# All cross-attention scores on 32-row tiles, half as wide block keys, and an order of work given piece by piece

## The chip, the cores and the metric

One core of one Trainium2 chip. The metric is the device time of one execution in microseconds (us). TensorE (PE) multiplies, its weight loads are listed as PEld, VectorE is DVE, ScalarE ACT, GpSimd POOL, and SyncE (SP) issues the transfers (DMA).

## What is computed

Four sequences x of 512 rows and 256 columns pass through two transformer blocks, all in fp32 accuracy. Layer 0 is cross-attention to 64 context rows (16 heads of 16 columns) and an MLP with exact GELU. Layer 1 is self-attention over the 512 rows, a second cross-attention to the same context, and a gated MLP; its weights are first rounded to 256 levels between the smallest and the largest entry of each matrix.

```
# layer 0
q, k, v = LN(x) @ Wq, LN(ctx) @ Wkv
x = x + softmax(q k' / 4) v @ Wproj + bproj
x = x + gelu(LN(x) @ W1 + b1) @ W2 + b2
# layer 1, every weight W replaced by fake_quant(W)
x = x + softmax(q1 k1' / 4) v1 @ o1 + o1_b        # self-attention on LN(x)
x = x + softmax(q2 k2' / 4) v2 @ o2 + o2_b        # cross-attention to ctx
h, g = split(LN(x) @ ff1 + ff1_b)
x = x + (h * gelu(g)) @ ff2 + ff2_b
```

## The kernel before

The work is cut into tasks, each named by engine, step and batch b (0 to 3): `xa` is the cross-attention of layer 0, `sa` the self-attention and `xb` the cross-attention of layer 1; `mlp0` and `down0`, and `gate`, `mlp1` and `down1`, are the two MLPs in eight slices of 128 hidden columns each. `graph()` (from line 118 on) writes all tasks down with an occupancy, a latency, what they depend on, which of the eight PSUM banks they claim and free, and which shared buffers they take and give. `order()` (L356) then plays the graph through once while the program is built: again and again it takes the ready task with the lowest rank, which is its possible start, less a share of the chain behind it, plus a shift `PUSH`; the shifts stand in the table `SHIFT` (L484), one number for each kind of task and batch. Where PE would stand idle by the plan for over 0.59 us, a task `warm` is put in: matmuls of the identity on itself (L1112), whose result nobody uses. The order that comes out is fixed: each engine runs its own list (`mine`, L584), and semaphores hold the dependences. Costs in the plan are estimates of the author's; a change of tile shape on PE costs nothing in it.

Every matmul of the fp32 products is split into high and low parts (fp32r, three passes, or two where the weight is an integer). PE uses five tile shapes: the whole array (projections, MLPs, transposes); 64-row tiles, two at a time (self-attention scores, `max:sa` L1199 and `exp:sa` L1241; and the cross-attention scores for the maxima, L1214); 32-row tiles, four at a time (the cross-attention scores for the exponentials, L1256 and L1260); 32-column tiles, four at a time (self-attention values, L1279); and tiles of 64 rows and 32 columns, eight at a time (cross-attention values, L1294).

Cross-attention of an instance and batch goes like this. Two projections `q:xa:m` (m = 0, 1; eight heads each) are split into high and low parts (`ql`, L1598 and L1600). POOL makes the block keys `kcb` (L1066): the 64 keys of each head beside each other, 4 heads x 64 = 256 columns, multiplied with a 0/1 `mask` (L1513) so that a row of the array only meets the keys of its own head. Then PE computes the scores once for the maxima: a task `max:xa:m:t2` (L1203 to L1217) covers 256 of the 512 rows with 12 matmuls of 64 rows and 256 columns into one pair of banks. DVE reduces that pair to 16 maxima per row (L1612), four such reductions for an instance and batch. The negated maxima are split, transposed on PE (L1230) and copied by ACT (L1462); PE computes the scores a second time, transposed and with the maxima added (L1256, L1260), ACT takes exponentials (L1478) in pairs of banks, PE multiplies with the values (L1294), and `out1` to `out3` transpose, normalise and project.

Self-attention has the same steps, with 32 maxima tasks (L1199; DVE L1607), 32 exponentials tasks (L1241; ACT L1478) and 16 value tasks (L1279) for each batch. Its parts go through DRAM and back (SP) to be stacked. DVE also takes the extremes of the weights of layer 1 (`stats`), and ACT changes its function table (L1478 for exponentials; L1500 and L1503 for the GELUs) whenever it goes from one kind to the other.

## Time and profile before

| what | us |
|---|---|
| three runs | 659.8, 660.96, 664.13 |
| their median | 660.96 |
| the profiled execution, its own time | 659.68 |
| its span, first to last instruction | 656.8 |
| PE, DVE, ACT, POOL busy | 618.5, 494.2, 393.8, 168.9 |

Busy time is the union of an engine's instructions. Matmuls overlap, so a matmul's own duration is longer than its distance to the next one; what a piece of PE's work costs is read from where the next piece starts. The granted clock of TensorE is given as a share of 2.4 GHz; 0.5 is 1.2 GHz.

### The profile page before, as it was taken

How to read it: one execution, taken by the hardware profiler on the slowest of the kernel's cores; microseconds unless marked ns; L12 is line 12 of the kernel's file. 1: busy time of each engine (PE TensorE's matmuls, PEld its weight loads, DVE VectorE, ACT ScalarE, POOL GpSimd, SP SyncE). 2: the span in 40 equal slices, each digit the busy share in tenths (PEclk: the TensorE clock that was granted, in tenths of full speed). 3: DMA queues.
4: the chain of work that ended last, by engine and by line, in shares of the span. 5: the costliest groups of instructions: out<-in, count | busy, mean ns of one | idle time of the engine just before them, and what ended most of it. 6: DMA issues, size and time to landing. Idle time of an engine off the chain costs nothing.

```text
span 656.8 us, 12058 instructions
## 1 busy us (share of the span) xinstructions
PE 618.5 (94%) x4444; PEld 432.0 (66%) x4444; DVE 494.2 (75%) x894; ACT 393.8 (60%) x543; POOL 168.9 (26%) x196
## 2 busy tenths in 40 slices
PE   6899999899999998889889899999999989999997
PEld 6778789789876662345333345788877434787886
DVE  5999966956677978897987855667779893685754
ACT  2774754676637446758565689764643688538452
POOL 4813257643202000015890012122300020112200
PEclk7999999999999998989998999999999999999999
DMA  7331000000472238402830000000185100000000
GB/s 248 118 103 49 8 1 9 7 2 11 148 195 48 99 111 240 131 8 97 205 88 3 4 4 1 1 1 1 37 239 146 34 4 3 1 1 1 1 33 32
DMA packets 21376, 40.68 MB, mean 62 GB/s; under 512 B 2656, under 2 KB 8448, under 8 KB 21056
## 3 DMA queue, kind: packets, MB, share of 16 engines
q1 hardware_dynamic: 21320, 39.91, 20.9%
q8 instruction: 37, 0.61, 0.4%
q14 instruction: 19, 0.16, 0.1%
HBM read 24.93 MB, written 14.97 MB: 61 GB/s over the span
## 4 chain that ended last, share of the span: by engine, by line
PE 75%; DVE 16%; issue 4%; ACT 2%; DMA 2%; SPq 1%; POOL 0%; DVEq 0%; ACTq 0%
PE banks L1094 28%; PE banks L1355 12%; DVE negmax L1607 8%; PE banks L1279 6%; PE banks L1112 5%; PE banks L1199 4%; PE banks L1241 4%; PE banks L1164 3%; PE banks L1305 3%; PE banks L1214 3%; PE banks L1294 2%; DMA raw1b<-in_w_dram 1%; PE banks L1256 1%; PE banks L1314 1%; DVE negmax L1612 1%
## 5 line engine op out<-in xcount | busy, mean ns | idle before, releaser
L1478 ACT ACTIVATE probs<-banks 128x1024 f32<-128x1024 f32 x160 | 155.2, 1025 | 50.3 <-PE banks L1241 42.2
L1607 DVE TENSOR_REDUCE negmax<-banks 128x2 f32<-128x1024 f32 x128 | 151.1, 1219 | 24.1 <-PE banks L1199 23.9
L1059 POOL TENSOR_TENSOR x<-x,rows 128x256 f32<-128x256 f32 x80 | 62.7, 817 | 66.7 <-DVE rowz L1574 66.7
L1038 POOL TENSOR_SCALAR vareps<-meanvar 128x4 f32<-128x4 f32 x20 | 5.2, 258 | 274.1 <-DVE meanvar L1566 273.6
L1279 PE MATMUL banks<-probs,vx 128*32 128x512 f32 x512 | 73.3, 648 | 0.1
L1688 DVE TENSOR_TENSOR hid_lo<-hid,hid_hi 128x512 fp32r<-128x512 f32 x64 | 45.9, 717 | 34.8 <-ACT hid_hi L1508 34.4
L1199 PE MATMUL banks<-k_stack,q_stack 48*128 48x512 f32 x256 | 58.5, 477 | 9.0 <-DVE negmax L1607 5.1
L1241 PEld LDWEIGHTS banks<-q_stack,k_stack 50*128 50x128 f32 x256 | 24.2, 191 | 59.5 <-issue 57.8
L1241 PE MATMUL banks<-q_stack,k_stack 50*128 50x512 f32 x256 | 56.0, 478 | 6.3 <-ACT probs L1478 3.3
L1508 ACT CAST hid_hi<-hid 128x512 fp32r<-128x512 f32 x64 | 39.7, 620 | 30.1 <-DVE hid L1681 29.2
L1094 PE MATMUL banks<-hiT,wn_b 128*128 128x512 f32 x128 | 51.3, 401 | 0.1
L1199 PEld LDWEIGHTS banks<-k_stack,q_stack 48*128 48x128 f32 x256 | 24.7, 189 | 40.3 <-issue 36.2
L1094 PE MATMUL banks<-loT,wn_b 128*128 128x512 f32 x128 | 50.5, 395 | 0.0
L1112 PE MATMUL banks<-ident 128*128 128x128 f32 x320 | 47.9, 299 | 1.5 <-POOL ident L1026 1.5
L1500 ACT ACTIVATE hid<-banks,vec 128x512 f32<-128x512 f32 x32 | 22.0, 689 | 43.3 <-PE banks L1094 43.2
L1112 PEld LDWEIGHTS banks<-ident 128*128 128x128 f32 x320 | 43.2, 210 | 6.8 <-issue 4.4
L1612 DVE TENSOR_REDUCE negmax<-banks 128x16 f32<-128x1024 f32 x32 | 37.6, 1216 | 10.7 <-PE banks L1214 10.5
L1409 ACT ACTIVATE full_t<-banks,vec 128x512 f32<-128x512 f32 x40 | 30.5, 775 | 17.7 <-PE banks L1164 17.6
L1355 PE MATMUL banks<-w_mlp_hi,hid_hi 128*128 128x256 f32 x128 | 37.4, 293 | 0.9 <-ACT probs L1478 0.9
L1580 DVE TENSOR_TENSOR loT<-full_t,hiT 128x512 fp32r<-128x512 f32 x40 | 30.6, 789 | 9.7 <-ACT hiT L1415 9.6
L1574 DVE TENSOR_SCALAR rowz<-x,meanvar,rstd 128x256 f32<-128x256 f32 x80 | 30.4, 444 | 8.1 <-POOL rstd L1041 6.4
L1503 ACT ACTIVATE hid<-banks,vec,qs 128x512 f32<-128x512 f32 x32 | 24.9, 777 | 19.0 <-PE banks L1094 19.0
(186 smaller groups left out, 1402.8 us busy)
## 6 DMA issues: line engine op xcount, KB each, us to landing
q_stack<-q_sa SPq DMA_DIRECT2D x32, 192.0 KB, 4.4
k_stack<-k_sa SPq DMA_DIRECT2D x32, 192.0 KB, 4.4
k_sa<-k_parts SPq DMA_DIRECT2D x8, 512.0 KB, 3.2
q_sa<-qx_rows SPq DMA_DIRECT2D x8, 512.0 KB, 3.1
raw1b<-in_w_dram SPq DMA_DIRECT2D x6, 512.0 KB, 4.6
x<-in_x_dram SPq DMA_DIRECT2D x4, 512.0 KB, 7.2
raw<-in_w_dram SPq DMA_DIRECT2D x2, 1024.0 KB, 9.8
raw1a<-in_w_dram SPq DMA_DIRECT2D x8, 256.0 KB, 2.8
```

The lines of the kernel that those rows point to most:

```text
L1059: nc.gpsimd.tensor_tensor(xs[b][:, t, :], xs[b][:, t, :], rows[:, r, :], ALU.add).then_inc(S(f"biased{b}"), 1)
L1094: last = nc.tensor.matmul(out_, lhs, rhs, start=(i == 0), stop=(i == len(pairs) - 1))
L1112: nc.tensor.matmul(o[:, 0:128], ident[:], ident[:], start=True, stop=True)
L1199: mm = nc.tensor.matmul(o[:, par, :], q_stack[b % 2][r:r + 3 * HD, hp, t * 128:t * 128 + 128], k_stack[b % 2][r:r + 3 * HD, hp, :], start= ...
L1241: mm = nc.tensor.matmul(o[:, par, :], k_stack[b % 2][r:r + 3 * HD + 2, hp, kt * 128:kt * 128 + 128], q_stack[b % 2][r:r + 3 * HD + 2, hp, ...
L1279: mm = nc.tensor.matmul(bank(pv)[VW * j:VW * j + VW, :], vx[b % 2][:, kt, h * VS:h * VS + VW], probs[:, (first + j) % NP, :], start=(kt == ...
L1355: mm = nc.tensor.matmul(o, a_, w_, start=(m == 0 and i == 0 and t % 2 == 0), stop=(m == M - 1 and i == len(ps_) - 1), skip_group_check=True)
L1478: nc.scalar.activation(probs[:, first % NP:first % NP + 2, :], o, ACT.Exp, scale=SCALE).then_inc(release((st, b)), 1)
L1508: nc.scalar.copy(hid_hi[:, m % 2, :], hid[work(LNS[int(name[-1])][-1], b)][:, m % 2, :]).then_inc(S("hid_hi"), 1)
L1607: nc.vector.tensor_reduce(negmax[b][:, t, c:c + 3:2], o, AX.X, ALU.max, negate=True).then_inc(release((st, b)), 1)
L1612: nc.vector.tensor_reduce(negmax[b][:, 2 * t2:2 * t2 + 2, :].rearrange("p i (r c) -> p r i c", r=2)[:, :, :, 4 * m:4 * m + 4], o.rearrange ...
L1688: nc.vector.tensor_tensor(hid_lo[w][:, m % 2, :], hid[w][:, m % 2, :], hid_hi[:, m % 2, :], ALU.subtract).then_inc(S("hid_lo"), 1)
```

## The change

Three things change. The scores for the maxima of cross-attention go on 32-row tiles like those for the exponentials: the block keys have 2 heads x 64 = 128 columns, and one task for each m (in place of two) issues 48 matmuls of 32 rows and 128 columns, four at a time, into two pairs of banks; both pairs become full in its last round. DVE's reductions stay four of 128 x 1024. POOL's multiplications are half as wide. The plan knows tile shapes (`tiling`), charges 0.19 us for a change of shape, and its costs of score and value tasks are new. And the order is no longer found from ranks: `PLACE` gives every single piece a number, and `order` takes the ready task with the lowest number; where two lists of PE differ, single pieces have moved within a batch's stage or into the neighbouring one. The fillers are put in by the same rule as before. The table `PLACE` (some 560 lines) is cut here to the lines that the text speaks of.

```diff
@@ -85,6 +85,17 @@
         self.tasks[key][2] += deps


+def tiling(st):
+
+    name, *rest = st.split(":")
+    if name in ("max", "exp"):
+        return "rows64" if rest[0] == "sa" else "rows32" if name == "max" else "rows32"
+    if name == "val":
+        return "cols32" if rest[0] == "sa" else "rows64 cols32"
+    return "whole"
+
+
+RETILE, PAIR, VAL = 0.19, 0.235, 0.88
 PE_LAT, ACT_LAT, DVE_LAT, POOL_LAT = 0.2, 0.2, 0.15, 0.2
 LOAD, SWITCH = 0.2, 1.3
 MM, MH, TR = 0.235, 0.12, 0.112
@@ -168,7 +179,7 @@
         add(ACT_, f"ck:{inst}", b, 0.3, ACT_LAT, [(PE, f"ck:{inst}", b)] + free_ +
             ([(POOL_, f"ck:{users[i - 1][0]}", users[i - 1][1])] if i else []))
         add(DVE_, f"ck:{inst}", b, 0.3, DVE_LAT, [(ACT_, f"ck:{inst}", b)], free=[(f"ck:{inst}", b)])
-        add(POOL_, f"ck:{inst}", b, 2.4, POOL_LAT, [(DVE_, f"ck:{inst}", b)])
+        add(POOL_, f"ck:{inst}", b, 1.3, POOL_LAT, [(DVE_, f"ck:{inst}", b)])
         add(ACT_, f"cv:{inst}", b, 0.45, ACT_LAT, [(PE, f"cv:{inst}", b)] + free_, free=[(f"cv:{inst}", b)])

     add(SP_, "rows:0", 0, 0.3, 3.0, [(POOL_, "lb:a1", b) for b in range(B)])
@@ -194,7 +205,7 @@
         w = {"xa": "proj", "sa": "o1", "xb": "o2"}[inst]
         for t in range(T):
             st = f"out1:{inst}:{t}"
-            add(PE, st, b, 4 * TR, PE_LAT, last + ([(PE, f"out1:{inst}:0", b)] if t else []), claim=[(st, b)], take=take if t == 0 else [],
+            add(PE, st, b, 4 * TR, PE_LAT, last + ([(PE, f"out1:{inst}:{t - 1}", b)] if t else []), claim=[(st, b)], take=take if t == 0 else [],
                 give=["arena"] if inst != "sa" and t == T - 1 else [])
             add(DVE_, st, b, 0.62, DVE_LAT, [(PE, st, b)] + ([(DVE_, f"out1:{inst}:0", b)] if t else []),
                 free=[(st, b)])
@@ -236,7 +247,7 @@
                 for t in range(T):
                     st = f"max:sa:{hp}:{t}"
                     m, h2 = hp // 4, hp % 4 // 2
-                    add(PE, st, b, 0.33, PE_LAT, [(SP_, f"qr:sa:{m}:{h2}", b), (SP_, f"kr:sa:{m}:{h2}", b)],
+                    add(PE, st, b, PAIR, PE_LAT, [(SP_, f"qr:sa:{m}:{h2}", b), (SP_, f"kr:sa:{m}:{h2}", b)],
                         claim=[(st, b, 0), (st, b, 1)])
                     add(DVE_, st, b, WIDE_MAX, DVE_LAT, [(PE, st, b)], free=[(st, b, 0), (st, b, 1)])
             add(DVE_, f"neg:sa:{qd}", b, 0.35, DVE_LAT, [(DVE_, f"max:sa:{hp}:{t}", b) for hp in (2 * qd, 2 * qd + 1)
@@ -259,7 +270,7 @@
                     free=[(st, b, 0), (st, b, 1)], take=["probs"] * 2)
                 previous = (PE, st, b)
             st = f"val:sa:{qd}:{kt}"
-            add(PE, st, b, 0.95, PE_LAT,
+            add(PE, st, b, VAL, PE_LAT,
                 [(ACT_, *previous[1:])] + ([(PE, "val:sa:%d:%d" % units[i - 1], b)] if i else
                                            [(ACT_, f"v:sa:{t2}", b) for t2 in range(2)]),
                 claim=[("pv", "sa", b, qd)] if kt == 0 else [], give=["probs"] * 4 + (["arena"] if i == 15 else []))
@@ -277,11 +288,11 @@
             add(DVE_, f"ql:{inst}:{m}", b, 0.66, DVE_LAT, [(ACT_, st, b)] + ([(DVE_, f"ql:{inst}:0", b)] if m else []),
                 free=[(st, b)])
         for m in range(F):
-            for t2 in range(2):
-                st = f"max:{inst}:{m}:{t2}"
-                add(PE, st, b, 0.8, PE_LAT, [(DVE_, f"ql:{inst}:{m}", b), (POOL_, f"ck:{inst}", b)],
-                    claim=[(st, b, 0), (st, b, 1)])
-                add(DVE_, st, b, WIDE_MAX, DVE_LAT, [(PE, st, b)], free=[(st, b, 0), (st, b, 1)])
+            both = [f"max:{inst}:{m}:{r}" for r in range(2)]
+            step = add(PE, both[0], b, 1.29, PE_LAT, [(DVE_, f"ql:{inst}:{m}", b), (POOL_, f"ck:{inst}", b)],
+                       claim=[(st, b, i) for st in both for i in range(2)])
+            for st in both:
+                add(DVE_, st, b, WIDE_MAX, DVE_LAT, [step], free=[(st, b, 0), (st, b, 1)])
         st = f"neg:{inst}"
         add(DVE_, st, b, 0.6, DVE_LAT, [(DVE_, f"max:{inst}:{m}:{t2}", b) for m in range(F) for t2 in range(2)], take=["neghl"])
         add(PE, st, b, 4 * TR, PE_LAT, [(DVE_, st, b)], claim=[(st, b)], give=["neghl"])
@@ -289,14 +300,14 @@
         previous = None
         for m in range(F):
             both = [f"exp:{inst}:{u}:0:0" for u in (2 * m, 2 * m + 1)]
-            step = add(PE, both[0], b, 1.1, PE_LAT, [(ACT_, f"neg:{inst}", b)] + ([(PE, f"exp:{inst}:0:0:0", b)] if m else []),
+            step = add(PE, both[0], b, 0.95, PE_LAT, [(ACT_, f"neg:{inst}", b)] + ([(PE, f"exp:{inst}:0:0:0", b)] if m else []),
                        claim=[(st, b, i) for st in both for i in range(2)], take=[] if m else ["arena"],
                        give=[("neg", inst, b, 0)] if m == F - 1 else [])
             for st in both:
                 previous = add(ACT_, st, b, WIDE_EXP, ACT_LAT, [step] + ([previous] if previous else
...
@@ -350,28 +361,15 @@

 CAPACITY = {"probs": range(NP), "parts": range(1), "neg": range(2), "work": range(3)}
 ONLY = {("work", "sa"): (0, 1), ("work", "xb"): (0, 1)}
-LEAN = 0.213
-
-
-def order(tasks):
+
+
+def order(tasks, place):

     after, missing = {k: [] for k in tasks}, {}
...
@@ -417,11 +415,11 @@

     while ready:
         best = None
-        for k, at in ready.items():
-            eng = k[0]
+        for k in sorted(ready, key=place.get):
+            eng, at = k[0], ready[k]
             occ, lat, deps, claim, free, take, give = tasks[k]
             lead = LOAD if eng == PE else 0.0
-            start = max(at + lead, engine[eng])
+            start = max(at + lead, engine[eng] + (RETILE if eng == PE and tiles != tiling(k[1]) else 0.0))
             for x_ in set(take):
                 kind, _, open_ = places(x_)
                 n = take.count(x_)
@@ -436,14 +434,15 @@
                 start, got = choose(claim, start)
                 if start is None:
                     continue
-            rank = (start - LEAN * (tail[k] / 100.0) + PUSH.get(k, 0.0), -tail[k])
-            if best is None or rank < best[0]:
-                best = (rank, start, k, got)
+            best = (start, k, got)
+            break
         assert best, ("stuck", list(ready), slots, bank_at)
-        _, start, k, got = best
+        start, k, got = best
         eng, st, b = k
         occ, lat, deps, claim, free, take, give = tasks[k]
         del ready[k]
+        if eng == PE:
+            tiles = tiling(st)
         if eng == ACT_:
             kind = "exp" if st.startswith("exp") else "gelu" if st.startswith(("mlp0", "gate")) else None
             if kind and kind != table:
@@ -480,105 +479,666 @@
     return [(e, st, b) for _, e, st, b in out], where, max(finish.values())


...
+PLACE = {
     "pe": {
...
+        ("exp:sa", 0): (680, 689, 693, 704, 718, 735, 744, 746, 751, 752, 758, 759, 769, 770, 782, 784, 787, 788,
...
+        ("mlp0", 2): (575, 579, 602, 607, 618, 641, 654, 671),
...
     "act": {
...
+        ("exp:sa", 0): (681, 690, 694, 712, 719, 736, 745, 747, 753, 754, 760, 761, 771, 772, 783, 785, 789, 790,
...
+        ("mlp0", 2): (576, 580, 603, 608, 619, 642, 655, 672),
...


 TASKS = graph()
-for _eng, _st, _b in TASKS:
-    _kind = ":".join(_x for _x in _st.split(":") if not _x.isdigit())
-    PUSH[_eng, _st, _b] = SHIFT[_eng].get(_kind, (0.0,) * B)[_b]
-ORDER, WHERE, END = order(TASKS)
+
+
+def places(tasks):
+
+    seen, place = {}, {}
+    for eng, st, b in tasks:
+        kind = ":".join(x_ for x_ in st.split(":") if not x_.isdigit())
+        n = seen.get((eng, kind, b), 0)
+        seen[eng, kind, b] = n + 1
+        place[eng, st, b] = PLACE[eng][kind, b][n]
+    return place
+
+
+ORDER, WHERE, END = order(TASKS, places(TASKS))


 def mine(eng):
@@ -690,7 +1250,7 @@
     q_at = top[0]
     q_stack = [new("q_stack0", [128, H // 2, R], F32R)]
     o_sa = [sb("o_sa0", [128, H // 2, R], F32, q_at)[0]]
-    kcb = [new(f"kcb{i}", [128, 2, 2, 4 * NK], F32R) for i in range(2)]
+    kcb = [new(f"kcb{i}", [128, 2, 2, 2 * NK], F32R) for i in range(2)]
     kc = new("kc", [128, 2, 2 * NK], F32R)
     vc = [new(f"vc{i}", [128, VN]) for i in range(2)]
     ctx_z = new("ctx_z", [128, C])
...
     picks = new("picks", [128, 4])
-    mask = new("mask", [128, 4])
+    mask = new("mask", [128, 2])
@@ -1066,8 +1626,8 @@
                         nc.gpsimd.tensor_tensor(
                             kcb[b % 2][:, :, hl, :].rearrange("p m (h k) -> p m h k", k=NK),
                             kc[:, hl, :].rearrange("p (m k) -> p m k", k=NK).unsqueeze(2).broadcast_to(
-                                [128, 2, 4, NK]).bitcast(F32),
-                            mask[:].unsqueeze(1).unsqueeze(3).broadcast_to([128, 2, 4, NK]),
+                                [128, 2, 2, NK]).bitcast(F32),
+                            mask[:].unsqueeze(1).unsqueeze(3).broadcast_to([128, 2, 2, NK]),
                             ALU.mult).then_inc(S("kcb_set"), 1)
                 elif name == "round":
                     i, a = ROUNDS[int(rest[0])]
@@ -1201,20 +1761,21 @@
                                               tile_position=(r, 0))
                     mm.then_inc(done((st, b)), 1)
                 elif name == "max":
-                    inst, m, t2 = rest[0], int(rest[1]), int(rest[2])
+                    inst, m = rest[0], int(rest[1])
                     qx = q_low[work(inst, b)][m]
                     drained(pe, (f"q:{inst}:{m}", b))
                     pe.wait_ge(S("kcb_set"), 2 * kc_count(inst, b))
-                    o = claim(pe, (st, b))
-                    for i in range(2):
-                        t = 2 * t2 + i
+                    pairs = [(f"max:{inst}:{m}:{r}", b) for r in range(2)]
+                    o = [claim(pe, key) for key in pairs]
+                    for t in range(T):
                         for n, (ql, kl) in enumerate(((0, 0), (1, 0), (0, 1))):
-                            for r in range(2):
-                                p_ = slice(64 * r, 64 * r + 64)
-                                mm = nc.tensor.matmul(o[:, r, i * 256:i * 256 + 256], qx[p_, ql, t * 128:t * 128 + 128],
+                            for g in range(4):
+                                p_, a_ = slice(32 * g, 32 * g + 32), t * 128
+                                mm = nc.tensor.matmul(o[g // 2][:, g % 2, a_:a_ + 128], qx[p_, ql, a_:a_ + 128],
                                                       kcb[b % 2][p_, m, kl, :], start=(n == 0), stop=(n == 2),
-                                                      tile_position=(64 * r, 0))
-                    mm.then_inc(done((st, b)), 1)
+                                                      tile_position=(32 * g, 0))
+                                if t == T - 1 and n == 2 and g % 2:
+                                    mm.then_inc(done(pairs[g // 2]), 1)
                 elif name == "neg" and rest[0] == "sa":
                     qd = int(rest[1])
                     pe.wait_ge(S("neg_cols"), negs_index[(st, b)] + 1)
@@ -1252,8 +1813,8 @@
                         o = [claim(pe, key) for key in pairs]
                         for n, (ql, kl) in enumerate(((0, 0), (1, 0), (0, 1))):
                             for g in range(4):
-                                p_, a_ = slice(32 * g, 32 * g + 32), g % 2 * 128
-                                nc.tensor.matmul(o[g // 2][:, g % 2, :], kcb[b % 2][p_, m, kl, a_:a_ + 128], qx[p_, ql, :],
+                                p_ = slice(32 * g, 32 * g + 32)
+                                nc.tensor.matmul(o[g // 2][:, g % 2, :], kcb[b % 2][p_, m, kl, :], qx[p_, ql, :],
                                                  start=(n == 0), stop=False, tile_position=(32 * g, 0))
                         for g in range(4):
                             p_ = slice(32 * g, 32 * g + 32)
@@ -1510,7 +2071,7 @@
         @block.vector
         def _(dve):
             dve.wait_ge(S("ident_ready"), 1)
-            nc.vector.tensor_reduce(mask[:], ident[:].rearrange("p (r h d) -> p h r d", r=2, h=4), AX.XY, ALU.add).then_inc(
+            nc.vector.tensor_reduce(mask[:], ident[:].rearrange("p (g h d) -> p h g d", g=4, h=2), AX.XY, ALU.add).then_inc(
                 S("mask_set"), 1)
             nc.vector.tensor_reduce(picks[:], ident[:].rearrange("p (g x l j) -> p j g x l", g=4, x=4, l=2)[:, :, :, 0, :],
                                     AX.XY, ALU.add).then_inc(S("picks_set"), 1)
@@ -1607,11 +2168,11 @@
                     nc.vector.tensor_reduce(negmax[b][:, t, c:c + 3:2], o, AX.X, ALU.max, negate=True).then_inc(
                         release((st, b)), 1)
                 elif name == "max":
-                    m, t2 = int(rest[1]), int(rest[2])
+                    m, r = int(rest[1]), int(rest[2])
                     o = filled(dve, (st, b))
                     nc.vector.tensor_reduce(
-                        negmax[b][:, 2 * t2:2 * t2 + 2, :].rearrange("p i (r c) -> p r i c", r=2)[:, :, :, 4 * m:4 * m + 4],
-                        o.rearrange("p r (i h k) -> p r i h k", i=2, k=NK), AX.X, ALU.max, negate=True).then_inc(
+                        negmax[b][:, :, 8 * r + 4 * m:8 * r + 4 * m + 4].rearrange("p t (i a) -> p i t a", i=2),
+                        o.rearrange("p i (t a k) -> p i t a k", t=T, k=NK), AX.X, ALU.max, negate=True).then_inc(
                         release((st, b)), 1)
                 elif name == "neg" and rest[0] == "sa":
```

## Rows read from the trace of the kernel before

**Rows 1.** The page: header, part 1, first line of the chain (part 4).

```profile
span 656.8 us, 12058 instructions
...
PE 618.5 (94%) x4444; PEld 432.0 (66%) x4444; DVE 494.2 (75%) x894; ACT 393.8 (60%) x543; POOL 168.9 (26%) x196
...
PE 75%; DVE 16%; issue 4%; ACT 2%; DMA 2%; SPq 1%; POOL 0%; DVEq 0%; ACTq 0%
```

**Rows 2.** Grouped lines, PE: shapes, count, busy us, mean ns, idle before.

```profile
L1112 PE MATMUL banks<-ident 128*128 128x128 f32 x320 | 47.9, 299 | 1.5 <-POOL ident L1026 1.5
```

**Rows 3.** The chain that ended last, pieces: start us, us, engine, count.

```profile
66.79 1.88 PE banks L1294 x32
...
84.48 1.41 PE banks L1355 x12
85.89 1.38 PE banks L1094 x6
...
231.45 1.61 PE banks L1355 x12
233.06 0.43 PE banks L1199 x2
...
432.65 1.75 PE banks L1305 x16
```

**Rows 4.** Stretches: length, then busy us of PE, PEld, DVE, ACT, POOL; clock.

```profile
80.00:160.00 80.00, 78.22 (x633) 68.25 (x632) 54.21 (x133) 45.84 (x73) 42.72 (x42) 1.00 0.02 5
200.00:400.00 200.00, 184.99 (x1108) 89.46 (x1105) 162.54 (x239) 130.80 (x162) 49.22 (x48) 0.95 0.29 82
```

**Rows 5.** PE's waits: us in total, times, longest.

```profile
PE banks L1199 <- DVE negmax L1607: 5.1, 7, 2.3
...
PE banks L1199 <- ACT probs L1478: 3.4, 7, 1.1
PE banks L1241 <- ACT probs L1478: 3.3, 5, 1.0
```

**Rows 6.** PE's timeline, 398 to 412 us: start, us, line, operands, count.

```profile
398.20 1.61 PE L1214 MATMUL banks<-kcb,qx_rows 64*128 64x256 f32 x24
399.75 1.09 PE L1164 MATMUL banks<-ident,rowz 128*128 128x128 f32 x8
...
402.30 0.40 PE L1241 MATMUL banks<-q_stack,k_stack 50*128 50x512 f32 x2
402.63 1.06 PE L1279 MATMUL banks<-probs,vx 128*32 128x512 f32 x8
...
410.73 0.97 PE L1256 MATMUL banks<-qx_rows,kcb 32*128 32x512 f32 x12
411.53 0.41 PE L1260 MATMUL banks<-negT,sel 32*128 32x512 f32 x4
411.93 0.98 PE L1214 MATMUL banks<-kcb,qx_rows 64*128 64x256 f32 x12
```

**Rows 7.** PE's timeline: first and last pieces of another shape than whole (322 changes).

```profile
27.41 1.33 PE L1214 MATMUL banks<-kcb,qx_rows 64*128 64x256 f32 x18 [2.09 <-DVE qx_rows L1598]
...
594.59 1.09 PE L1294 MATMUL banks<-probs,vc 64*32 64x512 f32 x16
```

**Rows 8.** PE's timeline at 419 us: the context's 64-column matmuls.

```profile
419.09 0.28 PE L1094 MATMUL banks<-ctx_hi,wn_a 96*128 96x64 f32 x1
419.20 0.28 PE L1094 MATMUL banks<-ctx_lo,wn_a 96*128 96x64 f32 x1
```

**Rows 9.** Grouped lines: cross-attention maxima on DVE, block keys on POOL.

```profile
L1066 POOL TENSOR_TENSOR kcb<-kc,mask 128x512 fp32r<-128x512 f32 x16 | 18.3, 1166 | 30.6 <-DVE kc L1551 30.6
...
L1612 DVE TENSOR_REDUCE negmax<-banks 128x16 f32<-128x1024 f32 x32 | 37.6, 1216 | 10.7 <-PE banks L1214 10.5
```

**Rows 10.** ACT's timeline at 213 us: a table load.

```profile
213.24 1.28 ACT L1500 ACT_TABLE_LOAD   x1
```

**Rows 11.** PE's timeline at 213 us.

```profile
213.36 0.51 PE L1199 MATMUL banks<-k_stack,q_stack 48*128 48x512 f32 x2 [1.11 <-ACT probs L1478]
```

More of the change, by code:

```diff
@@ L381, in order @@
     slots = {}
-    out, table = [], None
+    out, table, tiles = [], None, None
     def places(x_):
@@ L523 @@
[L523 to L527 removed]
+        ("ck:xa", 0): (35,),
+        ("ck:xa", 1): (103,),
@@ L567 @@
[L567 to L571 removed]
+        ("ctx0", 0): (0,),
+        ("ctxl:xa", 2): (95,),
```

547 lines of the change are left out of this document (485 added, 62 removed), and 170 rows, old and new, of tables (PLACE, SHIFT).

## The prediction

> **What bounds the kernel now.** I read the page first. Its header, its engine rows and its chain of waits show a span of 656.8 us in which PE is busy 94%, DVE 75% and ACT 60%, and a chain that is 75% PE and 16% DVE [rows 1]. The reader is to see that TensorE sets the time almost everywhere, and that DVE is second in line. PE's busy share is not all work, though: the grouped lines show 320 matmuls of the identity on itself that only fill idle time [rows 2]. At the 0.109 us of a transposition of that size (16 in 1.75 us [rows 3]) they are some 35 us.
>
> Next I read the table of stretches [rows 4]. From 80 to 160 us PE is busy 78.2 of 80 us and DVE only 54.2: dense PE work, where what PE saves comes off the time (the end of the kernel is like it). From 200 to 400 us, the self-attention of the batches 0 to 2, DVE is busy 162.5 of 200 us, 81%, and the granted clock is 0.95 on average, so 0.05 x 200 = 10 us of the full 2.4 GHz were not granted. PE's own waits, the third view, belong to that stage: the scores waited 5.1 us for DVE's maxima and 3.4 + 3.3 us for ACT's exponentials, 11.8 us together [rows 5]. There PE, DVE and ACT hand work to each other, and what PE saves may turn into waiting.
>
> Last I read PE's order of time around changes of tile shape. Whole-array 512-column matmuls take 1.38 us / 6 = 0.23 each; 12 matmuls of the down projection take 1.41 us among whole tiles, but 1.61 us behind a 64-row pair, and a pair between two whole pieces takes 0.43 instead of 0.23 [rows 3]: 0.20 extra on the way out and 0.20 on the way back. Other changes cost less and more: the pair at 402.30 is followed 0.33 us later by column tiles, 0.10 extra, and the four 32-row groups from 410.73 to 411.93 take 1.20 against 4 x 0.23, 0.28 extra [rows 6]. The commonest are those between whole tiles and 64 rows, so I price a change at 0.20 us, with ends of 0.10 and 0.28. Followed through PE's timeline from the first to the last [rows 7], the fillers left out, the shape changes 322 times: some 64 us.
>
> **The change part by part.** *Order and shapes.* Sorting the PE entries of PLACE by their number gives the new order: the same course, batch by batch, with single pieces moved. It has 276 changes of shape, 46 fewer. 31 of the 46 go between the first self-attention score and the first exponential of xb (some 185 to 410 us), 12 in the self-attention of batch 3. 46 x 0.20 = 9.2 us of PE time (4.6 with 0.10, 12.9 with 0.28). Weighted with PE's 75% of the chain: -6.9 us.
>
> *Cross-attention maxima.* Per instance and m, PE issued two tasks of 6 pairs of 64 rows and 256 columns, and now issues 12 groups of four of 32 rows and 128 columns: 8 instances x 2 x 12 = 192 rounds before and after. A round before: 24 such matmuls take 1.55 us up to the next shape [rows 6], less 0.20 for the change, over 12 pairs: 0.113 us. No row shows 32 rows with 128 columns. From below, transpositions of 128 columns take 0.109 each [rows 3]; from above, a four-group of 512 columns takes 0.23, like one whole matmul. So 192 x (0.109 - 0.113) = -0.8 us and 192 x (0.23 - 0.113) = +22.5 us. The nearest row is that of the context's 64-column matmuls, which also load fresh weights and start 0.11 us apart [rows 8]: short matmuls stop at that floor, so halving the columns gains nothing and loses nothing. I take 0 us. The exponentials' scores are the same matmuls on another slice: 0.
>
> The Trainium skill speaks against this part: "TensorE: Matmul & The Clock Gate", Part 2 (What happens when you issue a matmul), says that without hardware decode the sequencer spends about 62 ns on a MATMUL, so a group of four would take 0.248 us. By it the term would be 192 x (0.248 - 0.113) = +25.9 us. The trace nearly excludes it: 32 matmuls of 64 x 32 tiles follow each other in 1.88 us, 59 ns each with a shape change among them [rows 3]. Yet nothing there runs at the 28 ns that the new groups need.
>
> *Later maxima.* The first DVE reduction could start after 12 matmuls (about 0.75 us); now both pairs of banks fill only in the last three rounds of 48 (1.4 us), and four banks are claimed at once, with all later PE pieces queued behind that claim. The reductions keep their number and size, 32 of 1.2 us [rows 9]. Up to 0.65 us later for the first m of an instance; the second m's matmuls run beside the first one's reductions. Between 0 (other batches' work covers it) and 8 x 0.65 = 5.2 us. In the first 80 us and near 400 and 580 us little else is ready, so I count three instances: +2.0 us.
>
> *Block keys.* POOL's two multiplications per context, 1.17 us each [rows 9], halve. PE's listed waits name none of them, and the context's other steps and other batches cover them: 0. Without that cover it would be a gain of up to 1.2 us per context.
>
> *ACT tables.* In the order before, ACT alternates between exponentials and GELUs ten times, because the first exponentials of self-attention run among the GELUs of batch 2. In PLACE all eight GELUs of batch 2 (the last at 672) stand ahead of the first exponential (681): eight times. So two table loads of 1.28 us go. The one at 213.24 us touched PE, whose piece at 213.36 had waited 1.11 us for ACT [rows 10, 11]. Between 0 and -2.6, I take half: -1.3 us.
>
> *Waits.* What single-piece order does to the 11.8 us of waits and the 10 us of clock is the term with the least ground. On DVE's list the self-attention maxima now stand alone 19 times instead of 9, and the runs of 7 and 8 are gone, which gives PE banks at a steadier pace; but seven runs of five or six replace one of five. Ends: all those waits gone, -11.8; the clock's loss once more, +10. I take a quarter of the waits: -3.0 us.
>
> Sum: -6.9 + 0 + 2.0 + 0 - 1.3 - 3.0 = -9.2 us. The profiled execution took 659.7 us (its span and 2.9 us around it), 1.3 us below the median of 661.0. So 650.5 for an execution like it and 651.8 for the median: **652 us**, 1.4% faster.
>
> **The rivals.** *DVE holds self-attention.* If the reductions set the pace from 185 to 410 us, the 31 changes saved there only become idle time, and no waits go. For it: DVE at 81%. Against it: PE waited for its maxima only 5.1 us. What is left: 15 x 0.20 x 0.75 = -2.3, the tables -1.3, the maxima +2.0: 661.0 - 1.6 = 659.4, no difference. If the change doesn't do what it says, because fillers and late pieces bring the shape changes back near 322, the time is the same: 661.0 - 1.3 + 2.0 - 3.0 = 658.7.
>
> *Narrow groups cost as much as wide ones* (slower). If a round of four 128-column matmuls takes 0.23 us, PE gets 22.5 us more work, mostly in dense stretches; at 75% that is +16.9 us, and 651.8 + 16.9 = 668.7, 1.2% slower. For it: no row shows the form, and it doubles the matmuls of the piece. Against it: 64 columns at 0.11 us. It decides from the point where 192 x (round - 0.113) x 0.75 exceeds 9.2 us, a round of 0.177 us.
>
> *Waits and clock come back.* With the full 9.2 us, all 11.8 us of waits, half of the clock's 10 us, tables and maxima as above: 661.0 - 9.2 - 11.8 - 5.0 - 1.3 + 2.0 = 635.7. For it: the order is now free piece by piece. Against it: it is fixed beforehand, while waits depend on durations that vary.
>
> **How the numbers follow.** Forecast (642 to 654): 0.48. Waits and clock back: 0.12. DVE holds, or no effect: 0.27. Narrow groups, or waits that grow by the 10 us of the bound: 0.13. The runs before lie between 659.8 and 664.1, so 1% is about what a measurement here can tell from no change; faster by over 1% is below 654.4 us, slower above 667.6. Faster 0.60, same 0.27, slower 0.13. The range runs from the larger gain, 636, to just under the slow rival, 667; some 0.05 lies below it and 0.12 above. The likeliest case's own range is 642 to 654.
>
> **What would show it.** Right: rounds of the new maxima 0.11 us apart in PE's timeline, 1.4 us per m; about 280 changes of shape; eight table loads; PE's waits on maxima and exponentials below 11.8 us; a clock above 0.95 from 200 to 400 us. Wrong: maxima of 2.8 us per m (narrow groups); as many shape changes as before; DVE busy over 90% from 200 to 400 us with PE's waits on it grown (DVE holds); or more stretches at the lower clock than before, which would eat the gain whatever the shapes do.

## The result, and the profile after

The change took 641.8 us (median of four runs, 639.57 to 643.11) against 661.46 for the kernel before on the same chip: ratio 0.9696, 95% interval 0.9651 to 0.974, so 3.0% or 19.7 us faster. The forecast was 652, 1.4%: the direction was right, the gain was more than double. The profiled execution took 640.96 us with a span of 639.2, at a clock of 0.984 (before: 656.8 at 0.978). A ratio below is made from undisturbed runs alone, so it isn't always the quotient of the medians beside it.

The page of the kernel after: header, part 1, the chain by engine.

```profile
span 639.2 us, 12828 instructions
...
PE 606.4 (95%) x4830; PEld 430.7 (67%) x4830; DVE 490.4 (77%) x894; ACT 393.5 (62%) x541; POOL 160.9 (25%) x196
...
PE 68%; DVE 20%; issue 4%; ACT 3%; DMA 3%; POOL 1%; SPq 1%; DVEq 0%; POOLq 0%; ACTq 0%
```

Against [rows 1], the span is 17.6 us shorter. PE's idle time, span less busy, went from 656.8 - 618.5 = 38.3 to 639.2 - 606.4 = 32.8, 5.5 us less; PE's busy time shrank by 12.1. A part of that is the clock: 0.022 x 656.8 = 14.4 us were not granted before, 0.016 x 639.2 = 10.2 after, 4.2 less (an estimate from one execution of each kernel, and some of it fell on idle time). That leaves 7.9 us, which is about what the shape changes explain: counted through PE's timeline with the fillers in, they went from 333 to 296, 37 fewer.

Where it came from shows when both spans are cut at the same pieces of work: the first GELU slice of batch 0 and of batch 2, the first exponential of batch 1, its last values, the first gate, and the end. Before (length, then busy us of PE, PEld, DVE, ACT, POOL; clock):

```profile
77.67:197.51 119.84, 117.19 (x868) 100.52 (x869) 82.19 (x176) 67.95 (x106) 50.20 (x50) 1.00 0.19 52
197.51:288.29 90.78, 84.54 (x497) 45.42 (x497) 76.07 (x88) 55.30 (x70) 4.37 (x5) 0.96 0.40 113
288.29:353.77 65.48, 59.51 (x344) 26.47 (x342) 54.13 (x98) 41.90 (x52) 40.28 (x36) 0.92 0.37 99
...
506.77:656.80 150.03, 140.05 (x1058) 100.55 (x1056) 100.95 (x187) 87.82 (x115) 16.83 (x24) 0.99 0.04 12
```

And after, with the two stretches of [rows 4] below:

```profile
78.38:193.05 114.67, 112.67 (x869) 97.54 (x864) 76.85 (x178) 65.88 (x106) 48.25 (x48) 1.00 0.13 40
193.05:271.68 78.63, 77.39 (x487) 43.44 (x485) 73.92 (x84) 53.19 (x68) 3.85 (x5) 1.00 0.55 155
271.68:335.00 63.32, 59.40 (x366) 29.05 (x362) 58.52 (x104) 44.85 (x55) 5.21 (x8) 0.95 0.34 96
...
483.38:639.20 155.82, 145.39 (x1176) 104.36 (x1174) 103.95 (x189) 88.02 (x114) 18.09 (x26) 0.98 0.09 23
...
80.00:160.00 80.00, 78.16 (x658) 69.31 (x659) 52.69 (x140) 48.27 (x79) 38.34 (x38) 1.00 0.03 7
200.00:400.00 200.00, 190.70 (x1399) 99.09 (x1398) 170.87 (x256) 142.13 (x175) 51.76 (x52) 0.97 0.31 86
```

The reader is to see the second row: one stretch, 90.78 us before and 78.63 after, holds 12.2 of the 17.6 us, with PE idle for 6.2 us before and 1.2 after and the clock up from 0.96 to 1.00. The dense stretch ahead of it gives 5.2, though part of that is work that moved. The last one, cross-attention of the batches 2 and 3 and the gated MLP, is 5.8 longer. From 80 to 160 us PE is as busy as in [rows 4]; from 200 to 400 the clock is 0.97 where it was 0.95.

PE's waits after (total, times, longest):

```profile
PE banks L1724 <- DVE rowz L2135: 4.1, 4, 2.2
...
PE banks L1759 <- DVE negmax L2168: 2.6, 6, 1.0
...
PE banks L1802 <- DVE negmax L2168: 1.3, 5, 0.4
...
PE banks L1802 <- ACT probs L2039: 0.5, 2, 0.2
...
PE banks L1759 <- ACT probs L2039: 0.4, 2, 0.2
```

The three rows of [rows 5], 11.8 us, answer to 2.6 + 0.4 + 0.5 = 3.5 us. The wait of the transposes for `rowz`, 0.8 us before, has grown to 4.1 us; its longest, 2.2 us, stands at 573.9 us.

The new maxima in PE's timeline:

```profile
377.89 1.56 PE L1774 MATMUL banks<-kcb,qx_rows 32*128 32x128 f32 x48 [0.24 <-DVE negmax L2173]
379.39 0.74 PE L1802 MATMUL banks<-q_stack,k_stack 50*128 50x512 f32 x4
...
385.67 1.56 PE L1774 MATMUL banks<-kcb,qx_hi 32*128 32x128 f32 x48
387.16 1.06 PE L1840 MATMUL banks<-probs,vx 128*32 128x512 f32 x8
```

48 matmuls take 1.50 and 1.49 us up to the next piece, a shape change among them: 12 rounds of at most 0.125 us, and 0.11 if the change is taken off at 0.19. That is the forecast's 0.113, not the 0.23 of the slow rival. By the Trainium skill ("TensorE: Matmul & The Clock Gate", Part 2) a sequencer without hardware decode spends about 62 ns on a matmul, which by estimate would make 2.98 us of the 48. The trace shows half of that, 31 ns each with the change counted in, so that case is not the one here.

### The profile page after: what moved, and what is told of

It is laid out like the page before. It is cut to its first block, busy times and chain, and to the rows that moved or that the text cites. A ratio compares the mean times of both kernels' runs of the same rounds, so it can differ in the third digit from the quotient of the medians.

```text
span 639.2 us, 12828 instructions
## 1 busy us (share of the span) xinstructions
PE 606.4 (95%) x4830; PEld 430.7 (67%) x4830; DVE 490.4 (77%) x894; ACT 393.5 (62%) x541; POOL 160.9 (25%) x196
## 4 chain that ended last, share of the span: by engine, by line
PE 68%; DVE 20%; issue 4%; ACT 3%; DMA 3%; POOL 1%; SPq 1%; DVEq 0%; POOLq 0%; ACTq 0%
PE banks L1654 24%; PE banks L1916 10%; PE banks L1840 6%; DVE negmax L2168 6%; PE banks L1759 5%; PE banks L1802 4%; PE banks L1672 4%; PE banks L1855 3%; PE banks L1866 2%; DVE rowz L2135 2%; PE banks L1724 2%; PE banks L1774 2%; DVE six L2124 2%; DVE negmax L2173 2%; PE banks L1875 2%
## 5 line engine op out<-in xcount | busy, mean ns | idle before, releaser
L2249 DVE TENSOR_TENSOR hid_lo<-hid,hid_hi 128x512 fp32r<-128x512 f32 x64 | 44.6, 697 | 39.5 <-ACT hid_hi L2069 39.2
L1840 PE MATMUL banks<-probs,vx 128*32 128x512 f32 x512 | 68.1, 610 | 1.4 <-ACT probs L2039 0.6
L1619 POOL TENSOR_TENSOR x<-x,rows 128x256 f32<-128x256 f32 x80 | 60.6, 791 | 34.2 <-DVE rowz L2135 34.2
L1759 PE MATMUL banks<-k_stack,q_stack 48*128 48x512 f32 x256 | 55.5, 459 | 5.0 <-DVE negmax L2168 2.6
L2173 DVE TENSOR_REDUCE negmax<-banks 128x16 f32<-128x1024 f32 x32 | 37.4, 1215 | 14.8 <-PE banks L1774 14.6
```

What stands on the lines that cost most here:

```text
L1619: nc.gpsimd.tensor_tensor(xs[b][:, t, :], xs[b][:, t, :], rows[:, r, :], ALU.add).then_inc(S(f"biased{b}"), 1)
L1759: mm = nc.tensor.matmul(o[:, par, :], q_stack[b % 2][r:r + 3 * HD, hp, t * 128:t * 128 + 128], k_stack[b % 2][r:r + 3 * HD, hp, :], start= ...
L1840: mm = nc.tensor.matmul(bank(pv)[VW * j:VW * j + VW, :], vx[b % 2][:, kt, h * VS:h * VS + VW], probs[:, (first + j) % NP, :], start=(kt == ...
L2173: nc.vector.tensor_reduce(negmax[b][:, :, 8 * r + 4 * m:8 * r + 4 * m + 4].rearrange("p t (i a) -> p i t a", i=2), o.rearrange("p i (t a k ...
L2249: nc.vector.tensor_tensor(hid_lo[w][:, m % 2, :], hid[w][:, m % 2, :], hid_hi[:, m % 2, :], ALU.subtract).then_inc(S("hid_lo"), 1)
```

## The experiments

**Order or tiles.** Six kernels take the change apart. The first keeps order, plan and merged task of the new kernel, but puts the scores back on the old tiles:

```diff
-                            for g in range(4):
-                                p_, a_ = slice(32 * g, 32 * g + 32), t * 128
+                            for r in range(2):
+                                p_, a_ = slice(64 * r, 64 * r + 64), t * 128
...
-    kcb = [new(f"kcb{i}", [128, 2, 2, 2 * NK], F32R) for i in range(2)]
+    kcb = [new(f"kcb{i}", [128, 2, 2, 4 * NK], F32R) for i in range(2)]
```

> The changed kernel with its order kept, but the maxima of cross-attention again on two 64-row tiles and block keys of 256 columns (24 matmuls of 64 rows and 256 columns per m, both pairs of banks full at the end, as in the changed kernel). Theory 1, the order is everything and the tiles nothing: rounds of 0.117 us instead of 0.112, 192 of them, so 642 + 1 = 643 us, within 2 us of the changed kernel. Theory 2, the tiles carry a third or more of the 20 us: 648 us or more.

Measured: 641.61 us, ratio 0.9678 (0.962 to 0.9735). The tiles and the narrower keys carry nothing that can be measured (the interval overlaps that of the whole change); order, plan and merging carry it. The second keeps the new tiles and gives `PLACE` the positions that each piece had in the old order (the merged maxima at the place of the first half):

```diff
-        ("exp:sa", 0): (680, 689, 693, 704, 718, 735,
+        ('exp:sa', 0): (614, 620, 623, 627, 710, 718,
```

> The changed kernel with the order of the kernel before: the numbers of PLACE are the positions of the pieces in the old order, the two old maxima tasks of an m merged at the place of the first. 322 changes of shape. Theory 1 (order is everything): 659 to 663 us, like the kernel before. Theory 2 (tiles): 655 us or less.

Measured: 680.3 us, ratio 1.0255 (1.0178 to 1.0332): slower than before by more than either theory allowed. Something beside order and tiles cost some 20 us. It could be the banks that the new plan chose, its new costs, or the merged claim of four banks at once. Four later kernels tell these apart. The first has the old kernel's tasks, tiles and costs and the old order on every engine, and only the new function to place them:

```diff
-ORDER, WHERE, END = order(TASKS)
+ORDER, WHERE, END = order(TASKS, places(TASKS))
...
+RETILE = 0.0
```

> The order before on every engine, with its own split maxima tasks, tiles and costs, no charge for shapes; only the new function places the tasks, so that 995 of the 1110 bank and buffer choices differ from before. Theory A (the order, not the banks, is what counts, and the old order was slowed only by the merged maxima): 658 to 663 us, ratio 0.995 to 1.005. Theory B (banks that the new plan chooses do not suit the old order): 670 us or more.

Measured: 663.8 us, ratio 1.0006 (0.9971 to 1.004). In this order the choice of banks doesn't matter. With the new costs on top:

```diff
-RETILE = 0.0
+RETILE = 0.19
...
-                    add(PE, st, b, 0.33, PE_LAT,
+                    add(PE, st, b, 0.235, PE_LAT,
```

> As the kernel with the order before replanned, and with the new costs and the charge of 0.19 us for a change of shape; the maxima stay split in two tasks. Theory A: 658 to 666 us. Theory B: as slow as the old order with the new tiles, 675 to 685.

Measured: 668.97 us, ratio 1.0055 (1.0024 to 1.0086): a little, not the 20 us. The old order with the merged maxima and the old costs:

```diff
-RETILE, PAIR, VAL = 0.19, 0.235, 0.88
+RETILE, PAIR, VAL = 0.0, 0.33, 0.95
```

> The order before with the merged maxima (one task for each m, two pairs of banks at once) on 32-row tiles, but with the old costs and no charge for shapes. Theory A: the merged claim alone slows the old order, 675 us or more. Theory B: 658 to 665.

Measured: 678.09 us, ratio 1.0182 (1.0104 to 1.0261). So the merged maxima cost the old order (1.0182 - 1.0006) x 661 = 12 us, or 13 with the new costs (1.0255 against 1.0055). They came with the new tiles, which change nothing in the new order. Nor is it likely to be the place of the second half: in the order before, the two halves stand side by side 13 times of 16, and never more than five pieces apart. What is left is the claim of four banks at once; that is argued, since no run changes it alone. Last, the new order and costs with the maxima on the old tiles and split as before, the second half straight behind the first:

```diff
-            both = [f"max:{inst}:{m}:{r}" for r in range(2)]
-            step = add(PE, both[0], b, 1.29, PE_LAT, [(DVE_, f"ql:{inst}:{m}", b), (POOL_, f"ck:{inst}", b)],
+            for t2 in range(2):
+                st = f"max:{inst}:{m}:{t2}"
+                add(PE, st, b, 0.65, PE_LAT, [(DVE_, f"ql:{inst}:{m}", b), (POOL_, f"ck:{inst}", b)],
```

> The new order and costs, but the maxima as before in two tasks of 64 rows and one pair of banks each, the second straight behind the first. If the order carries the gain by itself: 640 to 646 us, ratio 0.968 to 0.977. If the gain needs the merged maxima: 652 or more.

Measured: 640.34 us, ratio 0.9647 (0.958 to 0.9715), as fast as the whole change. The order of the pieces, with the plan's costs, carries the gain by itself. The merged maxima, which cost the old order 12 us, cost the new one nothing that can be measured.

**Which stretch.** Two kernels, both with merged maxima and new tiles, change from one order to the other at the first GELU slice of batch 2 (193 to 198 us). Changing to the old order there:

```diff
-        ("gate", 0): (1390, 1398, 1406, 1415,
+        ('gate', 0): (1389, 1392, 1407, 1414,
```

> The changed kernel with the new order up to the first GELU slice of batch 2 (193 us in its trace) and the old order of everything else behind it. The two traces stand 4.5 us apart at that point, and the shape changes saved all lie behind it. Theory 1a (the gain of each stretch is its own): 661 - 4.5 = 656 to 657 us. Theory 1b (the early gain is lost again where the old order waits): 660 us or more.

Measured: 676.13 us, ratio 1.0194 (1.0129 to 1.0259). And from the old order to the new one:

```diff
-        ("exp:sa", 0): (680, 689, 693, 704, 718, 735,
+        ('exp:sa', 0): (683, 690, 696, 715, 720, 735,
```

> The reverse: old order up to the first GELU slice of batch 2, new order behind it. Theory 1a: 642 + 4.5 = 646 to 647 us. Theory 1b (stretches depend on each other): over 650 us.

Measured: 649.47 us, ratio 0.9775 (0.9699 to 0.9852). Without the fillers, as the kernels further down:

> Old order up to the first GELU slice of batch 2, new order behind it, no fillers. Theory 1 with the gain in the self-attention stretch, as the two traces have it (15 of 20 us between 193 us and the first score of xb): within 6 us of the changed kernel without fillers, and 10 us or more below the old order without fillers. If the gain needs the new order from the start: halfway or worse.

Measured: 655.1 us, ratio 0.9882 (0.9833 to 0.993), 11 us above the new order without fillers (below), where at most 6 were expected. Against the old order with the same merged maxima, the new order behind that point brings most of the difference: 4.8 of 5.6%, and 4.2 of 5.9% without fillers. Against the kernel before it is 2.3 of 3.0%, and only 1.2 of 2.9%. None of this can be read as the price of a stretch: wherever the old order stands in these kernels, it carries the merged maxima, which it does not bear. The cut at one point tells less than was hoped.

**The price of a change of shape.** In the new kernel, one matmul more in 32 slices of the last gated MLPs, once with 64 rows (two changes each, 64 in all) and once whole as a control; its result is overwritten by the slice itself:

```diff
+                    if b >= 2 and name != "mlp0":
+                        w_, x_ = weights(wn, 0, m * 128, 128)[0], hiT[w][:, 0, :]
+                        nc.tensor.matmul(o, w_[0:64], x_[0:64], start=True, stop=True, tile_position=(0, 0))
```

> The changed kernel with 32 extra matmuls in the dense end, one ahead of each gate and each mlp1 slice of the batches 2 and 3 (its result is overwritten): 64 rows, 128 x 512, so a 64-row tile between whole ones, 64 more shape changes. To be read against the control with whole-array extras. If a change costs 0.20 us and the dense stretch passes it on in full: 32 x 0.23 + 64 x 0.20 = 20 us over the changed kernel, 12.8 us over the control. If the drain is partly hidden (0.10 each): 6.4 us over the control.

> Control: the same 32 extra matmuls as whole-array ones of 512 columns, no shape change. 32 x 0.23 = 7.4 us over the changed kernel, 649 us, if the dense end is bound by PE alone; less if the fillers or waits there take some of it up.

Measured on one chip: 659.26 us with 64 rows (ratio 0.9925, 0.9896 to 0.9955) and 646.86 whole (0.9745, 0.9717 to 0.9773). The difference is 12.4 us over 64 changes, 0.194 each (0.17 to 0.21 by the scatter of the runs), which is the forecast's 0.20. The control lies some 3 us above the changed kernel (0.9745 against 0.9696, with overlapping intervals), where 32 x 0.23 = 7.4 were expected. PE's timeline of the kernel with 64 rows:

```profile
577.81 0.49 PE L1901 MATMUL banks<-hiT,wn_b 64*128 64x512 f32 x1
578.23 0.50 PE L1654 MATMUL banks<-hiT,wn_b 128*128 128x512 f32 x1
578.57 0.39 PE L1654 MATMUL banks<-loT,wn_b 128*128 128x512 f32 x1
578.80 0.39 PE L1654 MATMUL banks<-hiT,wn_b 128*128 128x512 f32 x1
...
582.32 0.40 PE L1654 MATMUL banks<-loT,wn_b 128*128 128x512 f32 x1
582.65 0.49 PE L1901 MATMUL banks<-hiT,wn_b 64*128 64x512 f32 x1
```

The added matmul takes 0.42 us to the next start, that one 0.34, and the whole one ahead of another added one 0.33, where whole ones take 0.23 each [rows 3]: 0.19 + 0.11 + 0.10 = 0.40 for two changes.

The same in the self-attention of the batches 0 to 2, 24 times: a whole matmul among 64-row scores, and as a control a 64-row one. Both are overwritten by the scores. Meant were 48 changes; PE's timeline, counted as above, has 337 against 296, 41 more, since at some places other shapes already stood ahead of the scores.

```diff
+                        if b < 3 and jp and kt % 2 == 0:
+                            nc.tensor.matmul(o[:, 0, 0:128], ident[:], ident[:], start=True, stop=True)
```

> The changed kernel with 24 extra whole-array identity products in the self-attention of the batches 0 to 2, each ahead of the second score pair of a unit (its result is overwritten): 48 more shape changes, 24 x 0.22 = 5.3 us of matmuls. To be read against the control. With a change at 0.20 us: 9.6 us over the control if PE sets the pace there, 7.2 us at the 75% of the forecast, under 2 us if DVE or ACT sets it.

> Control: at the same 24 places an extra 64-row score matmul of 512 columns, 0.23 us each, no shape change: 5.5 us of PE time. Over the changed kernel by 5.5 us if PE sets the pace, 4.1 us at 75%, about 0 if DVE or ACT does.

Measured: 647.02 us (ratio 0.9738, 0.9704 to 0.9773) and 639.97 (0.9635, 0.9581 to 0.969). The difference is 7.05 us over 41 changes, 0.17 each. But the control's four runs lie between 635.49 and 643.65 us, and by this scatter the difference is anything from 2 to 12 us, 0.05 to 0.30 a change. The control added up to 24 x 0.23 = 5.5 us of matmuls and took no longer than the change itself (ratio 0.9696): extra work of the same shape is hidden in self-attention, while changes of shape cost something there; how much is open.

**The fillers.** New and old kernel without them:

```diff
-WARM_FROM, WARM_SHARE, WARM_TIME = 0.59, 0.83, 0.2135
+WARM_FROM, WARM_SHARE, WARM_TIME = 1e9, 0.83, 0.2135
```

> The changed kernel without its fillers (322 in its trace, 35 us). Theory 1 (the gain of about 20 us is the order's own: 40 fewer shape changes, shorter waits, less time at the lower clock): still 15 to 25 us below the kernel before without fillers. Theory 3 (the new plan only places its fillers better): the difference shrinks below 8 us.

> The kernel before without the filler matmuls that its plan puts into foreseen idle time (320 in its trace, about 35 us); nothing else changes, they feed nothing. If the fillers lie in real idle time and hold the clock up: 663 us or more, with more time at the lower clock. If they stand ahead of work that was ready earlier than planned: 655 us or less.

> The changed kernel with the old order and no fillers. With its fillers (440) it took 680 us, 13 us of fillers more than the kernel before. Theory 1 says that tiles and merged maxima change nothing: within 4 us of the kernel before without fillers. Theory 2b (in the old order, maxima that claim four banks at once stall the pieces behind them): 6 us or more above it.

Measured: 643.75 us for the new kernel (ratio 0.9708, 0.9687 to 0.9728), 665.67 for the old one (1.0022, 0.9993 to 1.0052), 688.47 for the old order with the new tiles (1.0298, 1.0251 to 1.0346). Neither the gain nor the loss of the old order with merged maxima comes from the fillers.

**Single pieces.** In the old kernel's own trace, DVE's timeline within the stretch that gained most:

```profile
250.60 2.35 DVE L1607 TENSOR_REDUCE negmax<-banks 128x2 f32<-128x1024 f32 x2
254.98 1.22 DVE L1699 TENSOR_REDUCE ext<-raw1b 128x1 f32<-128x1024 f32 x1 [2.03 <-DMA raw1b<-in_w_dram]
256.12 1.21 DVE L1700 TENSOR_REDUCE ext<-raw1b 128x1 f32<-128x1024 f32 x1
257.24 1.22 DVE L1607 TENSOR_REDUCE negmax<-banks 128x2 f32<-128x1024 f32 x1
```

PE's timeline beside it:

```profile
255.43 0.91 PE L1241 MATMUL banks<-q_stack,k_stack 50*128 50x512 f32 x4
258.60 0.49 PE L1199 MATMUL banks<-k_stack,q_stack 48*128 48x512 f32 x2 [2.27 <-DVE negmax L1607]
```

And the stretches around it:

```profile
255.40:258.60 3.20, 0.94 (x8) 0.43 (x5) 3.06 (x3) 2.22 (x3) 0.00 (x0) 1.00 0.65 179
259.00:262.40 3.40, 3.40 (x16) 1.03 (x14) 3.27 (x3) 0.67 (x1) 0.00 (x0) 0.50 0.74 249
```

The longest wait in [rows 5], 2.3 us, is no matter of pace: DVE stood 2.03 us before a weight reduction whose transfer had not landed, with self-attention maxima queued behind it, and PE stood behind those. Right after PE had been busy 0.94 of 3.2 us, the clock was 0.50, that is 1.2 GHz, for the next 3.4 us. In the new order three maxima stand between this reduction and the one before it, where two stood, and DVE's waits name no weight transfer any more. The transfer itself also came sooner for it: SyncE issued it 8.9 us ahead of the reduction (at 238.35 us) and none of these transfers took over 7.6 us, while before DVE was ready 7.3 us after the issue (at 245.61) and the transfer took 9.3.

```profile
243.81 3.49 DVE L2168 TENSOR_REDUCE negmax<-banks 128x2 f32<-128x1024 f32 x3
247.22 1.21 DVE L2260 TENSOR_REDUCE ext<-raw1b 128x1 f32<-128x1024 f32 x1
```

So this one piece was moved in the old order, behind two more maxima, and no other (the numbers of those that it passed move up by one; the fillers are put in anew by their rule):

```diff
-        ('stats', 0): (127, 176, 186, 214, 220, 242, 245, 249, 752, 769, 786, 822, 834, 859),
+        ('stats', 0): (127, 176, 186, 214, 220, 242, 245, 249, 752, 784, 786, 822, 834, 859),
```

> The order before replanned, with one piece of DVE moved: the two reductions of weight extremes that waited 2.0 us for their transfer at 255 us stand behind two more maxima of self-attention. If that one wait behind DVE's list is a cause by itself: 659 to 662 us, ratio 0.994 to 0.998 (the 2.3 us that PE waited behind it). If the pieces around it fill the time again: no difference, 0.998 to 1.003.

Measured: 658.06 us, ratio 0.9908 (0.988 to 0.9936). That is 0.98% less than the same kernel without the move (1.0006), 6.5 us, or 3.5 to 9.5 with both intervals. In the trace without the move the wait was 2.8 us, and PE worked at half clock behind it:

```profile
260.03 0.80 PE L1740 MATMUL banks<-k_stack,q_stack 48*128 48x512 f32 x2 [2.84 <-DVE negmax L2148]
...
260.00:266.00 6.00, 5.97 (x24) 1.55 (x24) 4.67 (x4) 1.94 (x2) 0.00 (x0) 0.50 0.82 259
```

ACT runs the same list in both kernels. Two of its pairs of exponentials, ahead of the wait and behind it, without the move:

```profile
256.84 1.94 ACT L2019 ACTIVATE probs<-banks 128x1024 f32<-128x1024 f32 x2 [0.29 <-PE banks L1782]
...
266.65 1.94 ACT L2019 ACTIVATE probs<-banks 128x1024 f32<-128x1024 f32 x2 [1.25 <-PE banks L1782]
```

and the same two with the piece moved:

```profile
257.28 1.94 ACT L2019 ACTIVATE probs<-banks 128x1024 f32<-128x1024 f32 x2 [0.27 <-PE banks L1782]
...
261.57 1.94 ACT L2019 ACTIVATE probs<-banks 128x1024 f32<-128x1024 f32 x2 [0.22 <-PE banks L1782]
```

The first pair starts 0.4 us later, the second 5.1 us earlier: 5.5 us gained at this place, about the 2.8 of the wait and the 3.0 that 6.0 us at half clock lose. The wait is paid twice, once idle and once at half clock.

Behind this place the comparison is less clean, for the rule for fillers put in 32 more of them with the move, just as many as this stretch has more. From 240 to 290 us, the fillers and then all of PE, without the move:

```profile
240.00:290.00 50.00, 0.94 (x6) 0.74 (x6) 0.86 0.54 144
...
240.00:290.00 50.00, 44.42 (x257) 17.23 (x253) 39.21 (x40) 32.56 (x37) 1.06 (x1) 0.86 0.54 144
```

and with it:

```profile
240.00:290.00 50.00, 6.00 (x38) 4.77 (x38) 1.00 0.54 144
...
240.00:290.00 50.00, 48.17 (x318) 22.41 (x311) 42.53 (x44) 34.43 (x39) 1.06 (x1) 1.00 0.54 144
```

PE's idle time falls from 5.58 to 1.83 us, but 5.1 us more of its busy time are fillers. The first added one starts at 264.09 us, so the 5.5 us above are not theirs; the full clock from there to 290 us may be. Some of the 5.5 is given back (ACT is 3.6 us ahead at 345 us), and the two spans, 660.6 and 655.3 us, differ by 5.3. No run moves the piece without the added fillers.

The other piece tried there was the forecast's term for the function tables: the first four exponentials of batch 0, with the values behind them, go behind the last GELU of batch 2, which makes eight table loads of ten.

```diff
-        ('exp:sa', 0): (622, 628, 631, 635, 718, 726,
+        ('exp:sa', 0): (708, 709, 711, 713, 718, 726,
```

> The order before replanned, with the first four exponentials of self-attention of batch 0 (and the values piece behind them) moved behind the last GELU of batch 2, on PE and on ACT: eight table loads in place of ten. By the forecast's term for the tables (-1.3, at most -2.6): 661 to 663 us, ratio 0.996 to 0.999. If the exponentials among the GELUs are what cost the stage from 197 to 288 us most of its idle time: 655 to 659, ratio 0.987 to 0.993.

Measured: 665.98 us, ratio 1.0021 (0.9992 to 1.005). No gain: in this order the two loads are worth nothing, or what the exponentials lose by starting later makes up for it.

## Why the forecast was right in direction and wrong in size

**The failed step is the term for the waits**: "I take a quarter of the waits: -3.0 us", with the clock only as an end of the range. By the page the idle time of PE shrank by 5.5 us and the clock gave back some 4.2, together -9.7 where the term had -3.0. With that the sum is -15.9 in place of -9.2, against 19.7 us measured. Two errors made the term small. The rows of [rows 5] were read as one thing, the pace at which PE, DVE and ACT hand work on, of which an order fixed beforehand can mend a part. The longest of them was an accident of place, a reduction standing before its data, and DVE's timeline around 255 us would have shown it. And waits and clock were priced apart, while the trace shows half clock right behind the long wait: one moved piece gave 6.5 us (5.5 at its place in the trace), where its wait was 2.8. That is about a third of the 19.7 us, if the piece is worth as much in the new order, where its wait is gone too. (The term's reading of DVE's list is off by one: the new order has eight runs of five or six maxima, not seven. Nothing rests on it.)

**Shape changes** (-6.9): about right as far as it can be seen. The plan's order has 276, and with the fillers the trace shows 37 fewer, not 46. At the measured 0.194 these are 7.2 us if all of it is paid. The price of 0.20 was borne out in dense work; the weight of 75% was not, since the price in self-attention, where most of the changes went, came out only as 0.05 to 0.30. No run took back these 37 alone, so their share is reckoned, not shown.

**Narrow groups** (0): right. The slow rival needed rounds above 0.177 us; they take 0.11.

**Later maxima** (+2.0): not in the new order, where splitting them again gained nothing clear. DVE waited longer for them, 14.8 us (14.6 of it on PE) against 10.7 in [rows 9], and it was hidden:

```profile
L2173 DVE TENSOR_REDUCE negmax<-banks 128x16 f32<-128x1024 f32 x32 | 37.4, 1215 | 14.8 <-PE banks L1774 14.6
```

In the old order the same merging cost 12 to 13 us, well over the term's 5.2 at most. So its cost depends on what the order puts beside it, and a term of its own could not be had from the trace of one order.

**Block keys** (0): right as far as it can be seen. POOL's multiplications fell from 1166 to 639 ns, and the kernel with the old keys is as fast.

```profile
L1626 POOL TENSOR_TENSOR kcb<-kc,mask 128x256 fp32r<-128x256 f32 x16 | 9.9, 639 | 9.0 <-DVE kc L2112 9.0
```

**Tables** (-1.3): the two loads went, as forecast; taken away in the old order, with the first exponentials later, they gave nothing.

**The rivals.** "Waits and clock come back" (635.7 us, given a chance of 0.12) lies nearer to 641.8 than the forecast does: it had the mechanism and overstated it. The argument held against it, that a fixed order can't help waits that vary, was the wrong one, for the wait that mattered came from the order itself. "DVE holds self-attention" falls: DVE rose from 81% to 170.87 / 200 = 85% there, and the time fell all the same.

**What stays open.** One moved piece (6.5 us) and the shape changes (up to 7.2) make some 14 of the 19.7 us together, if both are worth in the new order what they are worth elsewhere. That the rest lies in smaller waits, the other two rows of [rows 5] among them, is likely but not shown: their pieces were not tried one by one.

## What to carry to other kernels

Follow each of the longest waits through to its origin before giving waits a share: an instruction that waits for a transfer on an in-order engine holds everything listed behind it, and moving that one instruction may be worth more than a whole change of tiles. Price a wait of TensorE together with the clock right behind it. Where a rule puts fillers in, hold them still when a single piece is moved, or the two can't be told apart. When a task is merged so that it claims twice as much at once, its price depends on the order around it, so measure it in that order; and a change of tile shape (0.19 us here, among dense work) is worth counting.

## What was unexpected in the hardware

A wait of 2.8 us was worth 5.5 us at its place, by the half clock behind it. Yet the fillers, which keep PE busy for 47.9 us [rows 2], changed the old kernel's time by 0.2% with an interval that holds no change, although the median of the mean clocks was 0.966 without them and 0.973 with them on the same chip. It is not that the clock fell only where PE had no work. In the profiled execution without fillers, the slowest of ten, PE was busy in nearly all of the longest stretch at half clock:

```profile
507.20:517.40 10.20, 10.02 (x37) 6.14 (x37) 8.45 (x16) 2.47 (x4) 0.00 (x0) 0.50 0.02 4
```

The fillers may cost about what their clock gives back; no run shows it. And 24 more matmuls of 64 rows in self-attention, up to 5.5 us of them, took no time that could be measured (0.9635 against 0.9696, the intervals overlap).
